# Two sets of filler matmuls around the quantised products left out

## What was changed

`keep_busy`, both calls of it and the two constants are left out. Nothing else is moved: the transposes of x1t are then followed directly by the wait for the weights' parts and the first quantised input, and the second product by the wait for the last quantised input.

```diff
--- before.py
+++ after.py
@@ -69,7 +69,6 @@
 Y_AT = (4, 1)
 
 QUADS = -(-FT // 4)
-WAIT_FOR_Q, WAIT_FOR_QI = 10, 9
 HALF = H // 2
 
 
@@ -630,11 +629,6 @@
                 mm = pe.transpose(ps[:, X1_BANK, k * P:(k + 1) * P], x1t[:, k, :], ident_f[:])
             mm.then_inc(pe_x1, 1)
 
-            def keep_busy(n):
-                for _ in range(n):
-                    pe.matmul(ps[:, QI_BANK, 0:S], ident_f[:], x1t[:, 0, :], start=True, stop=True)
-
-            keep_busy(WAIT_FOR_Q)
             pe.wait_ge(wq_parts, HK)
 
             def turn_q(g):
@@ -655,7 +649,6 @@
             product(0, range(HK)).then_inc(pe_g, 1)
             turn_q(1)
             product(1, range(HK)).then_inc(pe_g, 1)
-            keep_busy(WAIT_FOR_QI)
             pe.wait_ge(qi_ready, 1)
             for k in range(IK):
                 mm = pe.transpose(ps[:, QI_BANK, k * P:(k + 1) * P], it_f[:, k * P:(k + 1) * P], ident_f[:])
```

## The program it belongs to

```python
def _L1_ffn_ref(x, ...):                 # after the LoRA network of layer 1
    x_flat = x.reshape(-1, H).astype(bfloat16)
    qg, sg = _dynamic_quant(x_flat, inv_gate)
    qu, su = _dynamic_quant(x_flat, inv_up)
    gate_out = _quant_gemm(qg, sg, w_gate, s_wgate)
    up_out = _quant_gemm(qu, su, w_up, s_wup)
    inter = clip(silu(gate_out) * up_out, -10, 10).astype(bfloat16)
    qi, si = _dynamic_quant(inter, inv_inter)
    return _quant_gemm(qi, si, w_down, s_wdown)

x = x + _L0_ffn_ref(_L0_cond_ref(x, ...), ...)     # selected matrix, then 4-bit network
x = x + _L1_ffn_ref(_L1_cond_ref(x, ...), ...)     # LoRA network, then int8 network
```

## Where the time went without the edit

| | us |
|---|---|
| median of three runs (lowest, highest) | 147.36 (146.91, 148.81) |
| profiled execution, its own time | 148.48 |
| span in its trace, slowest core (core 7) | 146.7 |
| spans of cores 0, 4 | 145.8, 145.6 |
| spans of cores 1, 2, 3, 5, 6 | 142.0, 141.6, 144.5, 141.9, 142.6 |
| PE busy in the span | 102.6 |
| first `keep_busy` on TensorE, from 131.37 to 133.77 | 2.40 |
| second `keep_busy` on TensorE, from 139.00 to 141.17 | 2.17 |
| first quantised input ready to TensorE's last result, 134.29 to 144.4 | about 10 |

### Its profile

One profiled execution on the slowest core, in us unless ns is written; L12 is line 12 of the kernel. 1 busy time (PEld: TensorE's weight loads), 2 busy tenths in 40 slices (PEclk: granted clock), 3 DMA queues, 4 the chain that ended last, 5 costly groups with the idle time before them and its releaser, 6 DMA issues.

```text
span 146.7 us, 1783 instructions; the slowest of 8 cores (141.6 to 146.7 us)
## 1 busy us (share of the span) xinstructions
PE 102.6 (70%) x716; PEld 91.8 (63%) x716; DVE 90.7 (62%) x149; ACT 80.0 (55%) x98; POOL 15.2 (10%) x16
## 2 busy tenths in 40 slices
PE   0000006919999249759557999999999999996872
PEld 0000006819999148749557999999999854455751
DVE  0079776969991499999996995400894310009252
ACT  3449997999991499999999981000000210032210
POOL 0003000097000000000000000029800000000000
PEclk9999999999988855986997888889988889999999
DMA  2799970999999999999999999930000000000002
GB/s 52 210 352 286 294 292 21 311 265 312 311 325 323 351 350 355 301 358 337 333 313 347 269 346 203 379 123 0 4 0 0 4 0 0 0 0 0 0 0 72
DMA packets 8231, 28.60 MB, mean 195 GB/s; under 512 B 784, under 2 KB 1824, under 8 KB 7712
## 3 DMA queue, kind: packets, MB, share of 16 engines
q1 hardware_dynamic: 7696, 26.61, 56.2%
q0 software_dynamic: 384, 1.89, 3.5%
q10 hardware_dynamic: 144, 0.00, 0.0%
HBM read 28.24 MB, written 0.26 MB: 194 GB/s over the span
## 4 chain that ended last, share of the span: by engine, by line
PE 41%; DVE 23%; DMA 22%; ACT 8%; SPq 3%; issue 1%; DVEq 0%
DMA ring<-in_nf_q 22%; PE ps L548 15%; DVE ring L393 11%; PE ps L529 9%; PE ps L608 7%; DVE ring L408 6%; ACT ring L337 6%; PE ps L601 2%; PE ps L650 2%; PE ps L565 2%; PE ps L514 1%; SPq L250 1%; DVE ht L416 1%; ACT q_t L375 1%; DVE quant L472 1%
## 5 line engine op out<-in xcount | busy, mean ns | idle before, releaser
L337 ACT ACTIVATE ring<-ring 128x1024 f32<-128x1024 f32 (+4 forms) x77 | 71.9, 1009 | 12.1 <-DMA ring<-in_nf_q 11.4
L393 DVE TENSOR_SCALAR ring<-ring 128x1024 f32<-128x1024 f32 (+4 forms) x77 | 47.7, 665 | 16.5 <-DMA ring<-in_nf_q 15.6
L514 PE MATMUL ps<-yt,ring 128*128 128x128 f32 x224 | 32.0, 312 | 12.2 <-DVE ring L408 8.7
L514 PEld LDWEIGHTS ps<-yt,ring 128*128 128x128 f32 x224 | 30.7, 224 | 13.5 <-DVE ring L408 9.8
L540 PE MATMUL ps<-xt,cond_f 128*128 128x128 f32 x32 | 5.8, 364 | 23.2 <-DMA cond_f<-in_cond_w,index 23.2
L540 PEld LDWEIGHTS ps<-xt,cond_f 128*128 128x128 f32 x32 | 5.6, 276 | 23.2 <-DMA cond_f<-in_cond_w,index 23.2
L548 PE MATMUL ps<-x1t,w1g 128*128 128x128 f32 x88 | 18.7, 297 | 0.0
L548 PE MATMUL ps<-x1t,w1u 128*128 128x128 f32 x88 | 18.5, 295 | 0.0
L529 PE MATMUL ps<-ht,ring 128*128 128x128 f32 x112 | 16.0, 312 | 2.9 <-DVE ring L408 2.0
L408 DVE SCALAR_TENSOR_TENSOR ring<-ring,scale_gu 128x1024 f32<-128x1024 int32 (+1 forms) x15 | 17.2, 1146 | 1.2 <-DMA scale_gu<-in_sc_gu 1.2
L529 PEld LDWEIGHTS ps<-ht,ring 128*128 128x128 f32 x112 | 15.4, 224 | 3.3 <-DVE ring L408 2.2
(11 more groups left out here) (55 smaller groups left out, 70.4 us busy)
## 6 DMA issues: line engine op xcount, KB each, us to landing
ring<-in_nf_q SPq DMA_DIRECT2D x10, 1024.0 KB, 15.3
w1g<-in_w_g SPq DMA_DIRECT2D x4, 704.0 KB, 17.4
w1u<-in_w_u SPq DMA_DIRECT2D x4, 704.0 KB, 19.6
w1d<-in_w_d SPq DMA_DIRECT2D x2, 1280.0 KB, 25.7
scale_dn<-in_sc_dn SPq DMA_DIRECT2D x1, 1792.0 KB, 20.7
scale_gu<-in_sc_gu SPq DMA_DIRECT2D x2, 640.0 KB, 13.5
consts<-in_rows SPq DMA_DIRECT2D x1, 1152.0 KB, 16.0
wqg<-in_wq_gu SPq DMA_DIRECT2D x1, 1024.0 KB, 16.9
```

Source lines behind the costliest of these rows:

```text
L337: act_.activation(code(g, h, written), code(g, h, read), ACT.Copy, scale=a, bias=b).then_inc(step_done[h][k], 1)
L393: dve.tensor_scalar(code(g, h, written), code(g, h, read), a, b, ALU.mult, ALU.add).then_inc(step_done[h][k], 1)
L514: mm = pe.matmul(ps[:, GU_BANKS[j], (slot + g) * P:(slot + g + 1) * P], w[:, (2 * k + g) * P:(2 * k + g + 1) * P], yt[:, k, :], start=(k = ...
```

## A guess before measuring

The prediction took the tail's serial chain to bound the kernel: quantise on VectorE, transpose on TensorE, copy on ScalarE, product, three times. Adding 3.6 us for TensorE's slower clock to 147.4 gave 151.0 us, range 147.3 to 152.4.

## On the chip

Change in run time: +2.8%.

| | before | without the fillers |
|---|---|---|
| median of ten runs, us | 147.96 | 152.29 |
| lowest to highest, us | 146.91 to 149.31 | 150.09 to 155.8 |
| ratio, 95% interval | | 1.0284 (1.0218 to 1.035) |
| span of the profiled execution, slowest core | 146.7 | 148.5 |
| PE busy in that span, us | 102.6 | 101.0 |

The kernel is slower by 2.8%, or 4.2 us (3.2 to 5.2 by the interval), though TensorE has 38 instructions fewer in its program. In some executions of a program the cores of one die show a lower granted clock than those of the other and the time is longer; the ratio is taken from executions without that, and since the profiled one of after (150.27 us) is not among them, it is read in the tail alone.

The account below looks back on a forecast made before the run.

Parts of the forecast that it names:

- The fillers are not on the path, so leaving them out gains nothing: In the tail: removing 2.40 and 2.17 us of fillers shortens nothing, as TensorE still idles 0.53 and 0.59 us for VectorE.
- The gaps cost clock: In the tail: TensorE idle twice for some 2.7 us, so its clock falls to 0.50 between 133.5 and 137 us.
- The 4.7 us of TensorE on the chain double, if the clock falls ahead of the first transposes: Tail: TensorE's share of the chain, 2.44, 1.10, 0.75 and 0.44 us, doubles if the clock is halved from there on.
- On some cores it falls only after the first product, so 3.6 us: Tail: a fall after the first product leaves 2.9 us to double; mean with 4.7 is 3.8, taken as 3.6 us.
- No return before the end: Tail: once fallen, the clock stays down to the end, as the rest of the tail is half idle.
- The gaps may pass without a fall: Rival, tail: 2.7 us gaps keep clock 1.00, or it falls only after the second; 147.4 to 148.6 us; within 2%: 0.35.

## Review

### Why the prediction was right

It forecast slower, 151.0 us in a range of 147.3 to 152.4, and the median is 152.29, with the range only just holding it; 0.6 us of the 1.3 us between them is that before had a median of 147.96 in ten runs, not the 147.4 that the sum began from. The mechanism was as forecast; the size came out close partly by luck, as told below.

**The cause.** TensorE's granted clock falls from 1.00 to 0.50 (2.4 to 1.2 GHz) in the tail (from the copy of the LoRA network's result, x2b, to the last result) once no fillers stand in the wait for the first quantised input, and TensorE's part of the serial chain is stretched by it. On the slowest core the tail grew from 13.28 to 16.98 us. It can be added up from TensorE's pieces in the order of the chain: 0.46 (first transposes, 0.64 to 1.10), 0.86 (first product, 1.22 to 2.08), 0.42 (second transposes), 0.86 (second product), 0.25 (last transposes), and 0.85 from the start of the last product to the last result (1.74 to 2.59): 3.70. VectorE's and ScalarE's instructions in it kept their times. The kernel grew by 4.2 us (3.2 to 5.2), so the 3.70 lie within the measurement; whether the remaining 0.5 is anything was not settled. That it is the clock is seen within one execution: on one core the first product took 2.08 us at 0.50 and the second, of the same shape, 1.23 us at 1.00. With both sets kept but each matmul moving 8 columns in place of 128, TensorE idled only 0.63 us ahead of the first transposes, and yet the clock fell and the tail reached 17.87 us.

**"The fillers are not on the path, so leaving them out gains nothing": right.** The transposes of the first quantised input started 3.16 us after the start of the copy to x2b with the fillers and without them.

**"The gaps cost clock": right, and it is the first gap that costs most.** With only the first set left out the kernel took 150.88 us against 147.79 (ratio 1.003 to 1.0307), with only the second 148.41 (no difference established), and the tail grew by up to 3.2 and up to 1.1 us. The Trainium skill, page "TensorE: Matmul & The Clock Gate", section "What's actually happening", says that the default state is throttled and that activity releases the throttle. The trace agrees: with only the first set left out, the clock had fallen to 0.50 on seven cores, came back to 1.00 on all seven while the second set ran, and the last product took 1.22 us again.

**"The 4.7 us of TensorE on the chain double, if the clock falls ahead of the first transposes": too large.** At half clock the pieces took 1.6 to 1.9 times as long, not twice (last transposes 0.44 to 0.69, a product 1.22 to 2.08, the second transposes 0.45 to 0.87). Full half clock costs 3.7 us, not 4.7.

**"On some cores it falls only after the first product, so 3.6 us": right size from two wrong parts.** The prediction took a little under the mean of 4.7 us and of the 2.9 us left if the clock falls after the first product. The fall came earlier than that on most cores: four of eight have the whole 3.7 us, and only two grew by under 3.0. The smaller stretch and the earlier fall nearly cancelled, which is luck: the term of 3.6 us measured 3.7 in the trace and 4.2 (3.2 to 5.2) in the times.

**"No return before the end": wrong for two cores.** On cores 1 and 3 the second product ran at 1.00 again (1.22 and 1.23 us), and the clock fell once more in the second gap. Those two cores grew by 2.4 us, but they did not set the time.

**"The gaps may pass without a fall": did not happen here.** In the kernel before, TensorE had been idle for 3.4 us from 29.0 us on without a fall, and that made this rival look better than it was: the first gap in the tail was 2.76 us, and the clock fell in it or within 1.7 us after it on all eight cores. It is not impossible, though: with only the first set left out, one core of eight passed a gap of 2.77 us at 1.00, and its tail stayed at 13.28 us.

### What to carry to other kernels

Matmuls whose result nobody reads (fillers), placed where TensorE waits anyway, can pay: here 4.6 us of them, ended before the input came, delayed nothing, held the clock for the work behind the wait, and were worth 4.2 us. Read what a filler is worth from how much of TensorE's work lies on the chain behind the gap (the tail grew by up to 3.2 us with only the first gap left empty, by up to 1.1 with only the second), not from the gap's length (2.76 and 2.60 us). Look at the granted clock and not only at busy time: fillers of 128 columns held it here, those of 8 did not, and nothing between was tried. Check a filler's length at half clock too: 2.17 us became 3.3 to 3.7, more than the gap of 2.6, and delayed the chain (by 0.54 us on the core that was read).

### What the runs showed of the hardware that was not expected

- Twenty filler instructions with 8 columns each took 2.30 us, nearly as long as with 128 columns (2.40 us), and yet the clock fell to 0.50 on seven of eight cores by the first product. Eighteen more of them, 3.84 us of busy record at 0.50, did not bring it back, where those of 128 columns did within 3.3 to 3.7 us: a busy record and a clock at 1.00 are different things.
- The kernel without fillers had, on the eight cores of one execution, tails from 15.66 to 16.98 us. The clock fell on core 7 some 0.7 us ahead of the first transposes (at about 131.84 us) and on core 3 after them (at about 132.5 us, the transposes having started at 131.66). Before, the tail was 13.28 us on every core, within 0.01. Without the fillers the tail is not only longer but also scattered.
